# Regrouping the routing of the first expert layer, with its weight splitting on GpSimd

### What does this kernel compute?

```python
def ffn(x):                                   # 8 experts, 2 per token, F = 512
    xh = project_to_ball(x @ Wp + bp)
    dist = arccosh(1 + 2 * |xh - c|^2 / ((1 - |xh|^2)(1 - |c|^2)))      # to 8 centroids
    top_v, top_i = top_k(-dist, 2);  top_w = softmax(top_v)
    h = gelu(x @ W1[e] + b1[e]);     y = h @ W2[e] + b2[e]
    return sum over the two experts of top_w * y

x = x + 0.5 * ffn(layernorm(x))
x = x + attention(layernorm(x))               # 16 heads of 64, causal, low-rank k and v
x = x + 0.5 * ffn(layernorm(x))
```

### What was edited?

The first layer is routed in three groups of 8, 8 and 16 tiles. The low halves of the weights are computed on GpSimd ahead of its first list writes. The inverse deviation of tiles 8 to 15 is one power on GpSimd, and that of tiles 16 to 31 is computed in one go on VectorE. ScalarE takes the squares of a group ahead of the next normalization, and VectorE picks up a group's dot products in the middle of the group before it. The small buffers of single groups become arrays for all tiles. The adding back of the results stays in four parts of 8 tiles, and the third of them now waits for as many blocks as the fourth.

```diff
-    TOKEN_GROUPS = [[(g * WT, WT) for g in range(GROUPS)],
+    TOKEN_GROUPS = [[(0, 8), (8, 8), (16, 16)],
                     [(0, 8), (8, 8), (16, 6), (22, 6), (28, 2), (30, 2)]]
...
-        GROUP_BLOCKS = [[(TOP * P * (t0 + m) - E) // BLOCK + E for t0, m in gs] for gs in BACK_GROUPS]
+        def begun(f, tile):
+            end = min(t0 + m for t0, m in TOKEN_GROUPS[f] if t0 + m >= tile)
+            return (TOP * P * end - E) // BLOCK + E
+        GROUP_BLOCKS = [[begun(f, t0 + m) for t0, m in gs] for f, gs in enumerate(BACK_GROUPS)]
...
 # gpsimd
-            for g in range(GROUPS):
+            def split_lo(e):
+                pool.wait_ge(w_hi_done, e + 1)
+                G.tensor_tensor(split[e][:, WCOLS:2 * WCOLS], stage[e], split[e][:, 0:WCOLS].bitcast(F32), ALU.subtract) \
+                    .then_inc(w_lo_done, 1)
+            for e in range(4):
+                split_lo(e)
+            pool.wait_ge(var_done, 1)
+            G.tensor_tensor(rstd_all[:, WT:2 * WT], var_all[:, WT:2 * WT], powers[:, 0:1].broadcast_to([P, WT]), ALU.pow) \
+                .then_inc(rstd_done, 1)
+            for e in range(4, E):
+                split_lo(e)
+            for g in range(ROUTED):
                 scatter(0, g)
...
 # tensor
-                for g in range(GROUPS):
-                    if g + 1 < GROUPS:
-                        turn(g + 1)
-                        route(g + 1)
-                    positions(g)
+                turn(1)
+                route(1)
+                positions(0)
+                turn(2)
+                route(2)
+                turn(3)
+                positions(1)
+                route(3)
+                positions(2)
...
 # scalar
             def routing():
-                for e in range(2):
-                    split_hi(e)
+                split_hi(0)
+                split_hi(1)
                 normalize(0)
-                for e in range(2, 4):
-                    split_hi(e)
+                split_hi(2)
                 turned(0)
-                for e in range(4, E):
-                    split_hi(e)
+                split_hi(3)
+                squares(0)
+                split_hi(4)
                 normalize(1)
-                squares(0)
+                split_hi(5)
                 turned(1)
-                for g in range(1, GROUPS):
+                split_hi(6)
+                squares(1)
+                split_hi(7)
+                for g in range(2, GROUPS):
+                    normalize(g)
+                    turned(g)
                     squares(g)
-                    if g + 1 < GROUPS:
-                        normalize(g + 1)
-                        turned(g + 1)
...
 # vector
+            def group_dots(g):
+                dve.wait_ge(n2_done, g + 1)
+                for k, tiles in enumerate((slice(0, 3), slice(3, 6), slice(6, 8))):
+                    m = tiles.stop - tiles.start
+                    last = V.tensor_tensor(dot_all[:, g * WT + tiles.start:g * WT + tiles.stop, :], r_bank[k][:, 0:m, D:R_COLS],
+                                           bias_dots[:].unsqueeze(1).broadcast_to([P, m, E + 1]), ALU.add)
+                last.then_inc(dot_done, 1)
...
             def group_experts(g):
...
+                if g == 0:
+                    dve.wait_ge(rstd_done, 1)
+                    group_scale(1)
...
-                counts(WT).then_inc(sel_done, 1)
+                counts(m).then_inc(sel_done, 1)
+                if g + 1 < ROUTED:
+                    group_dots(g + 1)
...
             def routing():
-                group_moments(0)
+                link(group_moments(0))
+                group_roots(0)
                 group_scale(0)
                 router_centroids()
-                for e in range(2):
-                    split_lo(e)
                 router_columns()
-                group_moments(1)
                 router_weights()
-                group_scale(1)
-                for e in range(2, 5):
-                    split_lo(e)
-                for g in range(GROUPS):
-                    group_experts(g)
-                    if g == 0:
-                        first_owners(0)
-                    if g + 2 < GROUPS:
-                        group_moments(g + 2)
-                        group_scale(g + 2)
-                    if g == 2:
-                        for e in range(5, E):
-                            split_lo(e)
+                group_moments(1).then_inc(var_done, 1)
+                group_dots(0)
+                group_experts(0)
+                first_owners(0)
+                link(group_moments(2))
+                link(group_moments(3))
+                group_roots(2, 2)
+                group_scale(2, 2)
+                group_experts(1)
+                group_dots(3)
+                group_experts(2)
                 owners(0)
```

More of the change, by code:

```diff
@@ L43, in macaron_block @@
     PC = QT * (QT + 1) // 2 * P
-    TOKEN_GROUPS = [[(g * WT, WT) for g in range(GROUPS)],
+    TOKEN_GROUPS = [[(0, 8), (8, 8), (16, 16)],
                     [(0, 8), (8, 8), (16, 6), (22, 6), (28, 2), (30, 2)]]
-    BACK_GROUPS = [TOKEN_GROUPS[0], [(0, WT), (WT, WT), (2 * WT, WT), (3 * WT, WT // 2), (3 * WT + WT // 2, WT // 2)]]
+    BACK_GROUPS = [[(g * WT, WT) for g in range(GROUPS)], [(0, WT), (WT, WT), (2 * WT, WT), (3 * WT, WT // 2), (3 * WT + WT // 2, WT // 2)]]
     MOST = max(len(gs) for gs in TOKEN_GROUPS)
+    ROUTED = len(TOKEN_GROUPS[0])
+    MT = max(m for gs in TOKEN_GROUPS for t0, m in gs)
     LIST_TILES = sorted({m for gs in TOKEN_GROUPS for t0, m in gs})
@@ L129, in macaron_block @@
         block_no = sb("block_no", [P, BLOCKS])
-        stats = sb("stats", [P, WT, 6])
-        mean_var = sb("mean_var", [P, WT, 2])
+        stats = sb("stats", [P, QT, 6])
+        mean_var = sb("mean_var", [P, QT, 2])
         stats_2 = sb("stats_2", [P, QT, 6])
@@ L136, in macaron_block @@
         norm_2 = sb("norm_2", [P, 3, QT])
-        n2_on = sb("n2_on", [P, WT])
-        dot_on = sb("dot_on", [P, WT, E + 1])
+        n2_all = sb("n2_all", [P, TILES])
+        dot_all = sb("dot_all", [P, TILES, E + 1])
         root_on = sb("root_on", [P, WT])
@@ L141, in macaron_block @@
         tot_on = sb("tot_on", [P, E])
-        mean_var_r = [sb(f"mean_var_r{k}", [P, WT, 2]) for k in range(2)]
+        mean_var_all = sb("mean_var_all", [P, TILES, 2])
         stats_r = [sb(f"stats_r{k}", [P, WT, 6]) for k in range(2)]
[L144 to L151, removed]
+        var_all = sb("var_all", [P, TILES])
+        var_eps = sb("var_eps", [P, QT])
+        rstd = sb("rstd", [P, QT])
+        nmr_all = sb("nmr_all", [P, TILES])
+        rstd_all = sb("rstd_all", [P, TILES])
+        tok_s = sb("tok_s", [P, 7, MT])
+        tok_2 = sb("tok_2", [P, 3, TOP, MT])
         root, scale, xn2, one_m, m_1, k_1, n2_clip = (tok_s[:, k, :] for k in range(7))
@@ L156, in pair_v @@
             return tok_2[:, 1, :, :].rearrange("p a b -> p (a b)")[:, 0:m]
-        root_t = sb("root_t", [P, 2 * WT])
-        root_i = sb("root_i", [P, 2 * WT], I32)
-        pair_f = sb("pair_f", [P, 11, WT, E])
+        root_t = sb("root_t", [P, TOP * MT])
+        root_i = sb("root_i", [P, TOP * MT], I32)
+        pair_f = sb("pair_f", [P, 11, MT, E])
         def by_expert(k, m):
@@ L173, in macaron_block @@
         last_block = sb("last_block", [P, MOST, E])
-        pos_f = sb("pos_f", [P, TOP, WT])
-        pos_i = [sb(f"pos_i{k}", [P, TOP, WT], I32) for k in range(2)]
+        pos_f = sb("pos_f", [P, TOP, MT])
+        pos_i = [sb(f"pos_i{k}", [P, TOP, MT], I32) for k in range(2)]
         owner_i = sb("owner_i", [P, BLOCKS], I32)
@@ L232, in macaron_block, with pos_ps @@
         fold_ps = (pair[3], pair[0])
-        pos_ps = bank[5][:, 0:E * WT].rearrange("p (e t) -> p e t", t=WT)
         tot_ps = bank[5][:, P:P + E]
+        def pos_ps(m):
+            return bank[5][:, 0:E * m].rearrange("p (e t) -> p e t", t=m)
         yT_bank, h_bank, y_bank, xT_bank = bank[0], bank[2:5], bank[5:7], bank[7]
@@ L260, in macaron_block @@
         fold_mm, att_hi, att_lo = sem("fold_mm"), sem("att_hi"), sem("att_lo")
-        stat_done, xn_done, rT_mm, rT_done = sem("stat_done"), sem("xn_done"), sem("rT_mm"), sem("rT_done")
+        var_done, rstd_done, stat_done = sem("var_done"), sem("rstd_done"), sem("stat_done")
+        xn_done, rT_mm, rT_done = sem("xn_done"), sem("rT_mm"), sem("rT_done")
         route_mm, n2_done, dot_done = sem("route_mm"), sem("n2_done"), sem("dot_done")
@@ L343, in routed @@
             return b - 1 if r == 0 and 0 <= b - 1 < BATCH else None
-        def group_of(b):
-            g = max(g for g, (t0, m) in enumerate(TOKEN_GROUPS[1]) if t0 <= b * QT)
-            return g, b * QT - TOKEN_GROUPS[1][g][0]
         def group_slot(g):
@@ L509, in scatter @@
             def scatter(f, g, tiles=None):
-                n = f * GROUPS + g
+                n = f * ROUTED + g
                 t0, m = TOKEN_GROUPS[f][g]
@@ L646, in positions @@
             def positions(g):
```

(84 more changed lines are left out.)

### Where does the old version spend its time?

The page is one execution under the profiler, slowest core; times in us unless marked ns, Lnnn a source line. Parts: engine busy times, 40 slices in busy tenths (PEclk is TensorE's granted clock), DMA queues, the critical chain, the costliest instruction groups (busy, mean ns, idle before and its releaser), DMA issues.

```text
span 1089.9 us, 20994 instructions
## 1 busy us (share of the span) xinstructions
PE 892.0 (82%) x6059; PEld 714.4 (66%) x6059; DVE 797.5 (73%) x3228; ACT 678.1 (62%) x1923; POOL 597.1 (55%) x669
## 2 busy tenths in 40 slices
PE   3231259999979999999999999999999615999991
PEld 3121147777757888888778887787877514777771
DVE  6888738888847666667776677767777766888883
ACT  7221147777756877777777777677776304777771
POOL 1256625666665444454456754576756751666554
PEclk9655569999989999999999999999999856999996
DMA  9914726777645000000004000000000002777764
GB/s 325 353 43 143 286 77 228 239 243 261 206 142 192 2 2 2 2 2 2 1 2 170 17 12 2 2 16 17 11 2 17 26 30 75 239 238 245 265 220 145
DMA packets 58593, 122.67 MB, mean 113 GB/s; under 512 B 8296, under 2 KB 33264, under 8 KB 51568
## 3 DMA queue, kind: packets, MB, share of 16 engines
q1 hardware_dynamic: 47760, 100.38, 27.0%
q0 software_dynamic: 9984, 20.73, 5.6%
q10 hardware_dynamic: 736, 0.22, 0.1%
HBM read 77.67 MB, written 43.63 MB: 111 GB/s over the span
## 4 chain that ended last, share of the span: by engine, by line
PE 69%; DVE 14%; POOL 7%; issue 6%; ACT 2%; DMA 1%; POOLq 0%; DVEq 0%; SPq 0%; ACTq 0%
PE pair L791 9%; PE pair L809 9%; PE pair L843 7%; PE pair L820 7%; PE pair L731 4%; PE pair L732 4%; PE pair L733 4%; PE pair L700 3%; PE pair L702 3%; PE pair L701 3%; PE pair L711 3%; PE pair L712 3%; PE pair L719 3%; POOL pair_out L526 2%; POOL lists L518 2%
## 5 line engine op out<-in xcount | busy, mean ns | idle before, releaser
L573 POOL TENSOR_TENSOR big<-big,row_rec 128x256 f32<-128x256 f32 (+1 forms) x256 | 206.4, 828 | 224.0 <-DVE row_rec L1630 223.6
L1035 ACT ACTIVATE big<-xg_mem,neg_max 128x128 f32<-128x128 f32 (+1 forms) x512 | 226.8, 444 | 138.0 <-DVE neg_max L1571 138.0
L526 POOL DMA_INDIRECT pair_out<-yout_mem,row_i x184 | 189.5, 1030 | 154.7 <-DVE yout_mem L1499 111.0
L1571 DVE CUSTOM_DVE_ANT_0 xg_mem<-pair,later 128x128 f32<-128x128 f32 (+1 forms) x512 | 152.4, 354 | 82.5 <-PE pair L791 82.5
L518 POOL DMA_INDIRECT lists<-rec,pos_i x128 | 129.9, 1015 | 96.0 <-DVE pos_i L1256 61.7
L954 ACT ACTIVATE big<-pair,bias_at 128x512 f32<-128x512 f32 x184 | 126.8, 689 | 72.4 <-PE pair L702 68.4
L1480 DVE TENSOR_TENSOR ring_lo<-big,ring_hi 128x512 fp32r<-128x512 f32 x184 | 127.5, 694 | 53.1 <-ACT ring_hi L959 42.9
L791 PE MATMUL pair<-xg_mem 64*128 64x256 f32 (+1 forms) x1024 | 119.0, 351 | 0.5 <-DVE neg_max L1571 0.5
L791 PEld LDWEIGHTS pair<-xg_mem 64*128 64x128 f32 x1024 | 88.7, 187 | 39.8 <-issue 31.9
L843 PE MATMUL pair<-ident,big 128*128 128x128 f32 x768 | 106.6, 276 | 2.4 <-POOL big L573 2.3
L1035 ACT ACTIVATION_READ_ACCUMULATOR big<-xg_mem,neg_max 128x1 f32 x512 | 95.6, 187 | 0.0
(11 more groups left out here) (268 smaller groups left out, 2006.5 us busy)
## 6 DMA issues: line engine op xcount, KB each, us to landing
wring_mem<-wrec SPq DMA_DIRECT2D x46, 1024.0 KB, 6.9
lists<-empty SPq DMA_DIRECT2D x46, 264.0 KB, 5.1
xg_mem<-lists SPq DMA_DIRECT2D x46, 264.0 KB, 2.8
stage_mem<-pair_out SPq DMA_DIRECT2D x14, 512.0 KB, 7.5
wrec<-wring_mem SPq DMA_DIRECT2D x4, 1024.0 KB, 10.1
wrec<-att_w SPq DMA_DIRECT2D x4, 1024.0 KB, 11.1
pair_out<-yout_mem,row_i POOLq DMA_INDIRECT x184
x_tok<-in_x SPq DMA_DIRECT2D x4, 512.0 KB, 11.0
```

What stands on the lines that cost most here:

```text
L526: G.indirect_dma_start(pair_out[:, :], to, yout[n % 2][:, q, :], None).then_inc(y_stored[n % 2], 16)
L573: last = G.tensor_tensor(p_sb[k][:, :, cols], p_sb[k][:, :, cols], r, ALU.mult)
L1035: last = A(p_sb[k][:, j, cols], s_sb[k][:, j, cols], ACT.Exp, bias=neg_max[:, k, j, t:t + 1], scale=-1.0, accum_out=row_sum[:, k, j, t:t + 1])
L1571: last = V.tensor_tensor_reduce(s_sb[k][:, j, cols], s_bank[j][:, cols], later[:, cols], 1.0, 3e38, ALU.add, ALU.min, accum_out=neg_max[:, ...
```

### How fast was the old version?

| | |
|---|---|
| time, median of 3 | 1092.05 us |
| the profiled execution | 1091.99 us, span 1089.9 us |
| granted TensorE clock, mean | 0.914 |
| busy TensorE / VectorE / ScalarE / GpSimd | 892.0 / 797.5 / 678.1 / 597.1 us |
| chain that ended last, by engine | TensorE 69%, VectorE 14%, GpSimd 7%, issue 6%, ScalarE 2%, DMA 1% |
| 0 to 140 us of the span, busy TensorE / VectorE / ScalarE / GpSimd | 36.40 / 109.88 / 38.67 / 66.38 us |

### What was predicted before the run?

VectorE's chain of small steps, then GpSimd's writes, bound the start: rows 25 to 28 us earlier, 20.3 us more writes, last write about 6.5 us earlier, adding back costing 0 to 1; predicted 1086 us, range 1081 to 1091.

### Did it help?

Change in run time: +0.81%.

The changed kernel takes 1101.1 us (median of 4 runs, 1100.06 to 1101.74) against 1092.07 us for the kernel before on the same chip. The ratio is 1.0081 with a 95% interval from 1.0064 to 1.0099: 9 us slower, and outside the forecast range.

A forecast was written before the change was run, and what follows sets the result against it.

The forecast's parts named there:

- What bounds the stage: Up to 148 us: VectorE's chain of small dependent steps, then GpSimd's writes; an earlier start comes off the end nearly whole.
- The first group's rows at 39.5 instead of 44.0 us: First group's dots, squares taken ahead of the next normalization, start at about 21.5 us, so its rows come at 39.5.
- the miss of the last rows: Last group's rows were forecast at 93 to 96 us against 121.07 before, 25 to 28 us earlier in all.
- The low halves on GpSimd: Eight low halves moved off VectorE should take 2.1 us each on GpSimd, done near 38 us, before the first rows.
- From the first rows to the last: Second group's rows near 69 to 70 us; last group about 20 us plus some 3: rows at 93 to 96.
- The writes: GpSimd's 32 writes behind the last group, 20.3 us more; last write at 136 us against 142.56, about 6.5 less.
- The adding back, fetched after all blocks: Third part of the adding back, fetched later, should just arrive in time, at a cost of 0 to 1 us.
- The strongest way to slower: GpSimd's wide operations hold VectorE's small steps and its writes stretch: last rows at 105, time 1096 us; slower given 0.07.
- stretched writes: Part of the strongest way to slower: GpSimd's writes stretch as its wide operations hold up VectorE; no separate size given.

### Why was the prediction wrong?

The kernel is slower by 9.0 us, and the main cause is that VectorE's short steps are held up by the wide subtractions that moved to GpSimd. With these replaced by memsets (the low halves zero), and nothing else changed, the kernel took 1091.88 us instead of 1101.1. That leaves the work out; with the subtractions done on VectorE, as before the change, it took 1096.26 us, so their place costs 4.8 us. The other 3.9 us against the kernel before (1092.41 us beside these runs) are the new order and the group of 16, which had been counted as gains.

- **What bounds the stage: right.** The forecast said that VectorE's chain of small steps and then GpSimd's list writes set the start of the first block, and that a shift there reaches the end nearly whole. The last write moved by 8.76 us and the time by 9.0 us.
- **The first group's rows at 39.5 instead of 44.0 us, since its squares were taken ahead: this step failed.** They came at 55.0, 15.5 us late, and all of the miss of the last rows is here (110.0 against 94.5). 9.0 us of it go with the subtractions: without them the rows came at 45.9. Most of the other 6.4 us is the new order, which was taken to be free. Its own price shows where GpSimd did no wide operation at all, with the halves on VectorE and groups of 8: the rows came at 44.6, 5.1 us after the forecast. The first dots came at 22.86 and not 21.5; that figure could not hold from the start, as the route matmuls that began at 19.11 in the kernel before take 3.99 us, to 23.10, and the squares follow them. And the second group's dots waited 4.13 us for their squares inside the first group (3.70 us with the memsets), since their normalization could start only after VectorE had scaled it there. With the memsets, 1.4 us more are two steps that the memsets themselves held.
- **The low halves on GpSimd, at 2.1 us each and done near 38 us, before the first rows: wrong size, and wrong question.** They took 2.34 to 2.41 us and ended at 48.7. What mattered was that eight VectorE steps of 0.17 to 0.23 us took 0.90 to 2.35 us beside them, 14.2 us more in sum than they need. The first rows came 9.0 us earlier with the memsets; 3.3 us of the rest had been hidden in a wait for ScalarE that the held steps made shorter (0.39 instead of 3.70 us at the second dots), and about 1.9 us are steps that the memsets hold too.
- **From the first rows to the last: right in the sum.** 55 us were forecast for the other two groups; it took 55.1. Some of that is luck: the second group's rows came 31.3 us after the first's where 29.5 to 30.5 were forecast, and the last group's 23.8 us after those where it was about 25.
- **The writes: right.** By the forecast's terms (0.5 + 31 x 1.27 + 2) it is 41.9 us from the last rows to the last of 32 writes going out; it took 41.3.
- **The adding back, fetched after all blocks: no cost that could be seen.** VectorE sat idle ahead of none of the sixteen additions of its four parts. From the first block's load to the end the profiled executions take 944.9 us before and 946.1 after; with the halves on VectorE and groups of 8, where the third part waits for no more blocks than before, it is 946.2, so this difference does not come from the adding back.
- **The strongest way to slower was named, with a fair size and too small a chance.** It said that wide operations on GpSimd would hold VectorE, with the last rows at 105 us, 10.5 later than in the sum, and 1096 us in all. The subtractions took 9.0 us; the rows at 110.0 and the time of 1101.1 us have the price of the order on top. Its other half, stretched writes, did not come. It was given 0.07 although nothing in the kernel before spoke against it: in the routing of the first layer, no wide operation on GpSimd runs beside the steps. Its trace even hinted at it: beside GpSimd's list writes at least five single-input steps took 0.35 to 0.44 us instead of 0.17 to 0.20.

The other parts are smaller. With the halves on VectorE, the group of 16 costs 1.4 us (1096.26 against 1094.86); with the halves on GpSimd it costs 2.3 us (1101.1 against 1098.78). It brings the last rows 18 to 18.6 us earlier and puts 20.2 us of writes behind them. The new order alone costs 2.4 us against the kernel before (1094.86 against 1092.41). Order, group and halves, taken one after the other, are 2.4 + 1.4 + 4.8 = 8.6 us. They add up because each is measured from the one before, so the sum is no check of its own; that group and halves do not simply add shows in the group's two prices, 1.4 and 2.3 us, though these differ by little more than the spread of the runs.

The Trainium skill bears on this in "SBUF — State Buffer", section "Who interferes with whom": GpSimd and VectorE share a pair of ports, the loser is blocked for the whole instruction, and a VectorE instruction with two SBUF inputs meets only those GpSimd instructions that read SBUF. The traces here agree: a two-input step beside a subtraction, which reads SBUF, ends 0.02 to 0.08 us after it (20.66 and 20.64, 44.07 and 43.99), and beside a memset, which does not, a two-input step ran in its usual 0.17 us. Steps with one input were held beside both here: 2.35 us beside a subtraction, 0.94 us beside a memset.

### What carries over to other kernels?

Moving work to an idle engine is not free when the busy engine runs a chain of short dependent steps: the price can be up to the number of wide instructions times their length, put on the busy engine's path, and it is not enough that they finish in time. Here eight of 2.3 to 2.4 us are 18.9 us; 9.7 us of work left VectorE, and 14.2 us of held steps came back. Short waits in such a chain are a better place: two pairs of halves on VectorE fitted into waits that were there anyway. And a larger last group pays only if the steps it saves exceed the serial writes that it puts behind the last rows; 18 us against 20 us did not.

### What did the runs show of the hardware?

- A held VectorE step is shown as a long busy instruction and not as a wait. The eight held steps are in no list of waits; only their lengths give them away (128x8 in 2.22 us beside 0.17 us of the same line).
- Which steps are held depends on both sides. Beside a subtraction of 1024 columns on GpSimd, steps with two inputs, single-input steps and copies were held. Beside a memset of 1024 columns (0.95 us), two-input steps ran on, and an integer step and a copy took 0.94 and 0.79 us (a two-input step queued behind the copy came out late with it).
- GpSimd's list writes hold single-input steps as well. In the kernel before, this 8-column step took 0.42 us beside a write, against 0.17 us elsewhere, and ended with it (116.93 and 116.95):

```profile
115.99 0.96 POOL L518 DMA_INDIRECT lists<-rec,pos_i  x1 [0.31 <-issue]
...
116.51 0.42 DVE L1216 TENSOR_SCALAR blk_i<-blk_i 128x8 int32<-128x8 int32 x1
```

- It also works the other way. With the halves on VectorE, GpSimd's power of 8 columns took 2.58 us beside VectorE's subtractions, against 1.67 us in the kernel with no such neighbour:

```profile
20.57 2.36 DVE L1468 TENSOR_TENSOR wring_mem<-stage_mem,wring_mem 128x1024 fp32r<-128x1024 f32 x2
20.75 2.58 POOL L602 TENSOR_TENSOR rstd_all<-var_all,powers 128x8 f32<-128x8 f32 x1 [15.88 <-DVE var_all L1130]
```
